# Combine weights of the experts: spread over the partitions by DMA through DRAM instead of by TensorE, with the weighing moved to the next iteration

**Profiler page.** One profiled execution on the slowest core, in us unless ns is written; L12 is line 12 of the kernel. 1 busy time (PEld: TensorE's weight loads), 2 busy tenths in 40 slices (PEclk: granted clock), 3 DMA queues, 4 the chain that ended last, 5 costly groups with the idle time before them and its releaser, 6 DMA issues.

```text
span 216.2 us, 3759 instructions
## 1 busy us (share of the span) xinstructions
PE 198.9 (92%) x1128; PEld 163.2 (75%) x1128; DVE 172.9 (80%) x468; ACT 98.0 (45%) x202; POOL 108.6 (50%) x143
## 2 busy tenths in 40 slices
PE   7597799999799799999999799999997899999995
PEld 7564566757688569799877588898885888988894
DVE  5799999799869999994979999958799772734721
ACT  2573455362543293721633684504534344347600
POOL 6884887466336597653056894570346520008000
PEclk9969999999999999999999999999999699999999
DMA  5999511001002000000240000001000000010011
GB/s 175 382 375 311 168 21 55 2 24 53 0 6 68 0 3 0 0 3 26 84 134 0 0 0 0 0 24 49 24 0 3 0 3 27 6 67 0 0 46 54
DMA packets 9982, 11.86 MB, mean 55 GB/s; under 512 B 1136, under 2 KB 8432, under 8 KB 9968
## 3 DMA queue, kind: packets, MB, share of 16 engines
q1 hardware_dynamic: 9696, 11.43, 16.6%
q10 hardware_dynamic: 272, 0.26, 0.3%
HBM read 9.59 MB, written 2.10 MB: 54 GB/s over the span
## 4 chain that ended last, share of the span: by engine, by line
PE 45%; DVE 30%; ACT 10%; issue 8%; POOL 3%; DMA 2%; DVEq 1%; ACTq 1%; POOLq 0%
PE y_ps L307 7%; DVE z L764 6%; PE m_ps L281 6%; PE m_ps L283 5%; PE m_ps L282 5%; DVE z L747 5%; DVE st L717 4%; ACT xn L556 4%; DVE z L754 4%; PE y_ps L308 3%; DVE hw L869 3%; PE ob_ps L338 2%; ACT hh L583 2%; DMA x_sb<-x 2%; POOL rs L1002 2%
## 5 line engine op out<-in xcount | busy, mean ns | idle before, releaser
L307 PE MATMUL y_ps<-kv,toep 128*128 128x320 f32 x128 | 47.4, 452 | 2.9 <-DVE z L754 2.4
L764 DVE TENSOR_TENSOR z<-z 128x512 f32<-128x512 f32 x64 | 44.0, 693 | 0.1
L1028 POOL TENSOR_TENSOR z<-z 128x128 f32<-128x128 f32 x32 | 16.9, 527 | 51.9 <-DVE z L764 51.9
L1021 POOL TENSOR_TENSOR kv<-kx 128x512 f32<-128x512 f32 x32 | 33.8, 1060 | 0.0
L747 DVE TENSOR_TENSOR z<-y_ps,qx 128x320 f32<-128x320 f32 x64 | 30.8, 481 | 3.0 <-PE y_ps L308 2.9
L308 PEld LDWEIGHTS y_ps<-kv,toep 128*128 128x128 f32 x128 | 24.6, 192 | 10.5 <-issue 0.6
L583 ACT CAST hh<-hw 128x512 fp32r<-128x512 f32 x32 | 19.5, 625 | 28.4 <-DVE hw L869 28.4
L1039 POOL TENSOR_TENSOR hl<-hw,hh 128x512 fp32r<-128x512 f32 x16 | 22.2, 1407 | 19.4 <-ACT hh L583 19.4
L869 DVE TENSOR_TENSOR hw<-hg,ob_ps 128x512 f32<-128x512 f32 x32 | 21.3, 681 | 11.4 <-PE ob_ps L338 9.4
L308 PE MATMUL y_ps<-kv,toep 128*128 128x160 f32 x128 | 28.1, 302 | 0.0
L577 ACT ACTIVATE hg<-m_ps,b_sb 128x512 f32<-128x512 f32 x32 | 21.8, 694 | 13.5 <-PE m_ps L283 13.4
(11 more groups left out here) (140 smaller groups left out, 427.2 us busy)
## 6 DMA issues: line engine op xcount, KB each, us to landing
kx<-k SPq DMA_DIRECT2D x8, 384.0 KB, 3.2
toep<-ssm SPq DMA_DIRECT2D x4, 512.0 KB, 7.9
out<-x_sb SPq DMA_DIRECT2D x16, 128.0 KB, 1.7
x_sb<-x SPq DMA_DIRECT2D x1, 1024.0 KB, 11.7
hw<-w SPq DMA_DIRECT2D x2, 512.0 KB, 11.4
hg<-w SPq DMA_DIRECT2D x1, 1024.0 KB, 5.9
x_sb<-x SPq DMA_DIRECT2D x1, 512.0 KB, 6.5
x_sb<-x ACTq DMA_DIRECT2D x1, 256.0 KB, 3.3
```

Source lines behind the costliest of these rows:

```text
L307: nc.tensor.matmul(yp[:, 0:2 * n], toep[:, h, 0:P], k, start=True, stop=False)
L764: nc.vector.tensor_tensor(zz[:, :, 0:n], zz[:, :, 0:n], zz[:, :, n:2 * n], ALU.add).then_inc((fold1, fold2)[k], 1)
L1021: nc.gpsimd.tensor_tensor(dst, near, far, ALU.mult).then_inc(kv_ok, 1)
```

**Starting point.**

- measured time, median of 3 runs (range): 215.94 us (215.73 to 216.23)
- profiled execution: its time, and its span: 217.96 us, 216.2 us
- PE busy: 198.9 us (92%)
- DVE busy: 172.9 us (80%)
- ACT busy: 98.0 us (45%)
- POOL busy: 108.6 us (50%)
- chain that ended last: PE 45%, DVE 30%, ACT 10%, issue 8%, POOL 3%, DMA 2%
- DMA of kx, 384 KB each, issue to landing: 3.2 us (median of 8)
- DMA of the outputs, 128 KB each: 1.7 us (median of 16)
- repeat of an iteration (combine_T at 106.77 and at 152.74): 46.0 us

**Reference program.**

```python
x = x + xattn(ctx, ctx, layernorm(x), ssm_kernel, D, 8)   # 16 batches, 128 x 256
x = x + ffn(layernorm(x), w_gate, W1, b1, W2, b2)
# xattn, per head of 8 rows: kv = outer product of k and v over i, j; a causal convolution
# of kv along l with ssm_kernel, plus D * kv; then the sum over i with q
def ffn(x):                                # 2048 rows of 256, 8 experts, the top 2 count
    raw = softmax(x_flat @ w_gate)
    topk_w, topk_idx = top_k(raw, 2)
    topk_w = softmax(topk_w)
    combine = sum(one_hot(topk_idx, 8) * topk_w[..., None], axis=1)
    for e in range(8):
        h = gelu(x_flat @ W1[e] + b1[e], approximate=False)
        out = out + combine[:, e:e + 1] * (h @ W2[e] + b2[e])
    return out
```

**Change tried.** For the first three groups, ScalarE copies the eight rows of combine weights to `mix_sb`, a DMA writes them to DRAM, and four DMAs read two rows each to all 128 partitions of `spread_sb`, a ring of four rows of 512. VectorE weighs in place in `hx`, a ring of six, reading the weights from `spread_sb`. All eight weighings of such a group, with `high` and `low` behind them, stand in the next iteration. The last group keeps `spread` and its order. `xn` serves for both norms, and `pick` lies in the ring, so that the new tiles find room. The diff leaves out where small tiles and semaphores are declared and where the router names the tile of its result.

```diff
@@ -36,6 +36,9 @@
 CR = P
 WARM = 24
 CHUNKS = 4
+PAIRS = 4
+HX = 6
+MIX_ROW = P // 2
 QR = P // 4
 EPS = 1e-5
 
@@ -94,7 +96,6 @@
         mo2 = sb("mo2", [P, 7, GB])
         rs2 = sb("rs2", [P, GB])
         sh2 = sb("sh2", [P, GB])
-        xn2 = sb("xn2", [P, GB, L])
         xh = sb("xh", [P, NC, TOK], F32R)
         xl = sb("xl", [P, NC, TOK], F32R)
         lg_sb = sb("lg_sb", [P, GB, E])
@@ -117,19 +118,22 @@
         oh2 = sb("oh2", [P, GB, E])
         oh1w = sb("oh1w", [P, GB, E])
         oh2w = sb("oh2w", [P, GB, E])
-        comb = sb("comb", [P, GB, E])
         combh = sb("combh", [P, GB, E], F32R)
         comb2 = sb("comb2", [P, GB, 4, P // 4])
+        comb = comb2[:, :, 2, 0:E]
         cT = sb("cT", [P, TOK], F32R)
 
-        hg = sb("hg", [P, RING, TOK])
-        hw = sb("hw", [P, RING, TOK])
+        hx = sb("hx", [P, HX, TOK])
         hh = sb("hh", [P, E, TOK], F32R)
         hl = sb("hl", [P, E, TOK], F32R)
-
-        diag = hg[:].rearrange("p r (q l) -> p (r q) l", l=P)
-        w1_raw = hw[:].rearrange("p r (e i) -> p (r e) i", i=I).rearrange("p (c e) i -> p c e i", c=NC)
-        w2_raw = hg[:].rearrange("p r (e l) -> p (r e) l", l=L)
+        spread_sb = sb("spread_sb", [P, RING, TOK])
+        mix_sb = sb("mix_sb", [P, TOK])
+        mix = nc.dram_tensor("mix", (G - 1, E, TOK), F32).ap()
+
+        diag = hx[:, 0:RING].rearrange("p r (q l) -> p (r q) l", l=P)
+        w1_raw = spread_sb[:].rearrange("p r (e i) -> p (r e) i", i=I).rearrange("p (c e) i -> p c e i", c=NC)
+        w2_raw = hx[:, 0:RING].rearrange("p r (e l) -> p (r e) l", l=L)
+        pick = hx[:, RING:HX].rearrange("p r (e i) -> p (r e) i", i=P)
 
         y_ps = [pb(f"y_ps{i}") for i in range(2)]
         m1_ps = [pb(f"m1_ps{i}") for i in range(2)]
...
@@ -231,12 +238,28 @@
                 src = k_src[bass.ds(g, 1), :, hs].rearrange("g p h n -> p (g h) n")
                 sp.dma_start(kx[:, hs].rearrange("p h c b w -> p h (c b w)"), src).then_inc(kx_in[i], 16)
 
-            def next_k(g):
-
-                for i in range(2):
-                    sp.wait_ge(kv_ok, g * STEPS + (i + 1) * (STEPS // 2))
-                    sp.wait_ge(square_ok, g * STEPS + (i + 1) * (STEPS // 2))
-                    load_k(g + 1, i)
+            def next_k(g, i):
+
+                sp.wait_ge(kv_ok, g * STEPS + (i + 1) * (STEPS // 2))
+                sp.wait_ge(square_ok, g * STEPS + (i + 1) * (STEPS // 2))
+                load_k(g + 1, i)
+
+            def spread_mix(n):
+
+                sp.wait_ge(mix_ok, n + 1)
+                sp.dma_start(mix[n], mix_sb[MIX_ROW:MIX_ROW + E, :]).then_inc(mix_out, 16)
+                sp.wait_ge(mix_out, 16 * (n + 1))
+                if n == 0:
+                    sp.wait_ge(wl_ok, CHUNKS)
+
+            def spread_rows(n, i):
+
+                k = E // PAIRS
+                after(sp, hw_ok, n * E + (i - 1) * k)
+                row = mix[n, i * k:(i + 1) * k]
+                src = bass.AP(tensor=row.tensor, offset=row.offset, ap=[[0, P], [1, k * TOK]])
+                dst = spread_sb[:, i % 2 * k:(i % 2 + 1) * k].rearrange("p e t -> p (e t)")
+                sp.dma_start(dst, src).then_inc(spread_in[i], 16)
 
             def store(n):
 
@@ -262,10 +285,20 @@
             sp.dma_start(wg_sb[:], wgate.rearrange("(c p) e -> p c e", p=P)).then_inc(w_in, 16)
             sp.dma_start(b1_sb[:], b1t).then_inc(w_in, 16)
             sp.dma_start(b2_sb[:], b2).then_inc(w_in, 16)
-            next_k(0)
-            with nc.sync.Fori(1, G - 1) as g:
-                next_k(g)
-                store(g - 1)
+            next_k(0, 0)
+            next_k(0, 1)
+            for g in range(1, G):
+                if g < G - 1:
+                    next_k(g, 0)
+                if g > 1:
+                    store(g - 2)
+                spread_mix(g - 1)
+                spread_rows(g - 1, 0)
+                spread_rows(g - 1, 1)
+                if g < G - 1:
+                    next_k(g, 1)
+                spread_rows(g - 1, 2)
+                spread_rows(g - 1, 3)
             store(G - 2)
             store(G - 1)
             sp.wait_ge(stored, 16 * B)
@@ -346,8 +379,6 @@
                             pe.wait_ge(z_ok, (n + 1) * H)
                     elif t < 2:
                         pe.wait_ge(gelu_ok, n * E + 7 + t)
-                    else:
-                        pe.wait_ge(hw_ok, n * E + 5 + t)
                 if t == 0 and experts[-1] == E - 1:
                     pe.wait_ge(low_ok, 2)
                 o = (last_ps if last else down_ps)[t][:, 0:L]
@@ -383,7 +414,7 @@
                     pe.wait_ge(xn2_ok, g * GB + b + 1)
                     for c in range(NC):
                         t = nc.tensor.transpose(tr_ps[c][:, b * P:(b + 1) * P],
-                                                xn2[:, b, c * P:(c + 1) * P], ident[:])
+                                                xn[:, b, c * P:(c + 1) * P], ident[:])
                         if b == GB - 1:
                             t.then_inc(x2T_ps, 1)
 
@@ -450,30 +481,21 @@
                 up(0, 2)
                 combine_T(0)
                 up(0, 3)
-                pe.wait_ge(pick_ok, 1)
-                spread(0, 0)
-                spread(0, 1)
                 convolve(1, 5)
 
             def iteration(t, nxt):
 
                 n = t - 1
-                spread(n, 2)
                 up(n, 4)
                 convolve(t, 6)
-                spread(n, 3)
                 up(n, 5)
                 convolve(t, 7)
-                spread(n, 4)
                 up(n, 6)
-                spread(n, 5)
                 up(n, 7)
                 if nxt:
                     inputs_T(t + 1)
                     convolve(t + 1, 0)
                 attention_T(t, nxt)
-                spread(n, 6)
-                spread(n, 7)
                 if nxt:
                     convolve(t + 1, 1)
                 down(n, range(LOW_POOL))
@@ -502,10 +524,11 @@
                 up(t, 2)
                 combine_T(t)
                 up(t, 3)
-                spread(t, 0)
-                spread(t, 1)
                 if nxt:
                     convolve(t + 1, 5)
+                else:
+                    spread(t, 0)
+                    spread(t, 1)
 
             def last_group(n):
 
@@ -563,7 +586,7 @@
             def normed(g):
 
                 after(act, x2T_ps, g * NC)
-                norm(g, xn2, rs2, sh2, shift2, xn2_ok)
+                norm(g, xn, rs2, sh2, shift2, xn2_ok)
                 after(act, m1_ok, g * E)
                 for c in range(NC):
                     act.wait_ge(x2T_ps, g * NC + c + 1)
@@ -572,20 +595,25 @@
             def gelu(n, e):
 
                 act.wait_ge(m1_ok, n * E + e + 1)
-                if e >= RING:
-                    act.wait_ge(hw_ok, n * E + e - RING + 1)
-                nc.scalar.activation(hg[:, e % RING, :], m1_ps[e % 2][:], ACT.Gelu,
+                if e >= HX:
+                    act.wait_ge(hl_ok, n * LOW_POOL + e - HX + 1)
+                nc.scalar.activation(hx[:, e % HX, :], m1_ps[e % 2][:], ACT.Gelu,
                                      bias=b1_sb[:, e:e + 1], scale=1.0).then_inc(gelu_ok, 1)
 
             def high(n, e):
 
                 act.wait_ge(hw_ok, n * E + e + 1)
-                nc.scalar.copy(hh[:, e, :], hw[:, e % RING, :]).then_inc(hh_ok, 1)
-
-            def combine(n):
-
+                nc.scalar.copy(hh[:, e, :], hx[:, e % HX, :]).then_inc(hh_ok, 1)
+
+            def combine(n, last=False):
+
+                rows = slice(MIX_ROW, MIX_ROW + E)
+                if not last:
+                    after(act, mix_out, 16 * n)
                 act.wait_ge(cT_ps, n + 1)
-                nc.scalar.copy(cT[:], tr_ps[1][:]).then_inc(cT_ok, 1)
+                if not last:
+                    nc.scalar.copy(mix_sb[rows, :], tr_ps[1][rows, :]).then_inc(mix_ok, 1)
+                nc.scalar.copy(cT[0:MIX_ROW, :], tr_ps[1][0:MIX_ROW, :]).then_inc(cT_ok, 1)
 
             def router(n):
 
@@ -604,8 +632,10 @@
 
                 act.wait_ge(consts, 1)
                 nc.scalar.mul(nident[:], ident[:], -1.0).then_inc(nident_ok, 1)
+                for t in range(GB):
+                    nc.scalar.mul(cT[MIX_ROW:P, t * P:(t + 1) * P], ones[MIX_ROW:P, :], 0.0)
                 act.wait_ge(consts, 2)
-                nc.scalar.copy(pickr[:], pick[:]).then_inc(pick_ok, 1)
+                nc.scalar.copy(pickr[:], pick).then_inc(pick_ok, 1)
                 for s in range(RING):
                     square(0, s)
                 norm1(0)
@@ -640,22 +670,22 @@
                 combine(0)
                 square(1, 7)
                 gelu(0, 3)
-                high(0, 0)
-                high(0, 1)
 
             def iteration(t, nxt):
 
                 n = t - 1
                 gelu(n, 4)
+                if nxt:
+                    square(t + 1, 0)
                 gelu(n, 5)
-                if nxt:
-                    square(t + 1, 0)
```

(105 more changed lines are left out.)

**Predicted.** TensorE bounds the router half of an iteration, VectorE the half that weighs, norms and folds. Terms of about +0.9 us per full iteration, twice, and -0.4 us in the last gave +1.4 us: 217.3 us, range 214.4 to 219.4 us.

**Effect.** Slower: a run takes 4.6% more time than it did.

The changed kernel takes 226.09 us (median of 4 runs, 225.91 to 226.66), against 216.08 us before (215.73 to 216.87): a ratio of 1.0463, 95% interval 1.0427 to 1.0498. It is 10.0 us slower.

What follows compares the result with a forecast made beforehand.

Steps and rivals of the forecast that it cites:

- the price of the operand: Weighing reads SBUF instead of PSUM, so VectorE and GpSimd disturb each other: expected some 0.3 us per iteration.
- Moving two weighings into VectorE's half: Weighings 0 and 1, 0.68 us each, leave the router half for the weighing, norming and folding half: about +1.3 us.
- spreads gone: Eight spread matmuls per group go; only spreads 0 to 2 lie in the router half and chain: -0.7 us.
- a wait dropped: The wider ring drops a wait of about 0.3 us before weighing 6.
- GpSimd's low parts ahead of its folds: GpSimd does its first two low parts before the folds that attention_T waits for: about +0.3 us.
- the freed TensorE: Last iteration, chain through the transposes of attention_T behind the folds: -0.4 us counted for TensorE being freed.
- The transfers: Store and 512 KB spread take an estimated 6 us from combine; attend 5 and 6 cover that.

**Why the prediction was wrong.**

It forecast 217.3 us with 219.4 as the upper bound; the kernel took 226.09 us. The direction was right, and one term of the sum was far too small.

**The main cause.** A weighing is VectorE's product of an expert's hidden rows with their combine weights. If it reads both from SBUF and starts while GpSimd works on 128 columns or more, it ends only after GpSimd's instruction; if it reads the weights from PSUM, it doesn't wait. Weighings with a PSUM operand took 672 to 690 ns, in the changed kernel with an SBUF operand 677 to 1756. With the operand put back to PSUM, and order and DMAs left as changed, the kernel took 218.31 us: 7.8 of the 10.0 us are gone. With the operand alone moved to SBUF in the old order it took 221.98 us, 5.6 more than before.

| weighing reads | old order | new order, with the DMAs |
|---|---|---|
| PSUM | 216.34 us | 218.31 us |
| SBUF | 221.98 us | 226.09 us |

The order (with the DMAs, and without the 24 spreads on TensorE) costs 2.0 us by itself and the operand 5.6, together 7.6; the change that has both costs 10.0 (the changed kernel was measured in another session, beside 216.08 us for the kernel before). The two strengthen each other: the new order puts weighings 2 and 3 next to GpSimd's first two low parts (its 128x512 subtractions that make the second part of a float32 number), 2.62 us for the pair against 1.27 from PSUM. With these low parts cut to 8 columns the pair took 1.55 us and the kernel 221.14.

**The step that failed: the price of the operand.** The prediction saw that VectorE and GpSimd disturb each other when both read SBUF, and put 0.3 us on it in each of the two full iterations. It measured (226.09 - 218.31) / 3 = 2.6 us per iteration over all three. The traces agree: with the SBUF operand the iterations took 2.6, 2.5 and 2.4 us longer than with PSUM in the same order. The 24 weighings themselves account for most of it: at a mean of 945 ns instead of 680 they took 6.4 us more.

The forecast took its price from the low parts that VectorE makes, also with all operands in SBUF. Two of its 16 instances took 939 and 943 ns, the others 678 to 693, since only these two started while GpSimd worked on a fold. The trace of before held a better measure, VectorE's own fold of 128x512 (a sum of two halves in the attention, both from SBUF), which takes 0.68 us alone. VectorE and GpSimd, before (start us, us):

```profile
113.79 1.11 DVE L764 TENSOR_TENSOR z<-z 128x512 f32<-128x512 f32 x1
...
113.31 1.04 POOL L1021 TENSOR_TENSOR kv<-kx 128x512 f32<-128x512 f32 x1
```

This fold started during GpSimd's product of 128x512 and ended 0.55 us after it; another, at 159.83, started during a low part and took 1.26 us. So the bound for an SBUF operand is not the worst case of an instruction elsewhere; it is the GpSimd instruction during which the weighing will start, 1.27 to 1.45 us for a low part in the second iteration of the change. Weighing 2 began 0.24 us into a low part (124.19 to 125.64) and ended 0.55 us after it, at 126.19, 1.76 us in all. Of the 24 weighings 13 were held in this way and took 0.94 us or more.

The Trainium skill, page "SBUF — State Buffer", section "Who interferes with whom", says that a VectorE instruction with two SBUF inputs contends with a GpSimd instruction that reads SBUF, and that one with at most one SBUF input, outside the 2-port perf modes, doesn't. The Trainium skill, page "SBUF — State Buffer", section "SBUF: two separate sides", calls the shared port pair an exclusive lock that the first to start holds for the whole instruction. By that, weighing 2 would wait for the end of the low part and then run, and the trace agrees: 125.64 is the end of the low part and 126.19 that of the weighing. The weighings from PSUM beside low parts of the same length agree as well, 673 to 690 ns. One kind of instruction does not agree with a lock for the whole instruction: GpSimd's power of 128x4 reads SBUF and lasts 1.39 us, and the three weighings from SBUF that began 1.03 to 1.04 us into it took 0.68 us.

**Moving two weighings into VectorE's half: the direction right, the size not settled, and one term right by luck.** The sum for the order, without the disturbance, was -0.7 (spreads gone) + 1.3 (weighings moved) - 0.3 (a wait dropped) + 0.3 (GpSimd's low parts ahead of its folds) = +0.6 us per full iteration and -0.4 in the last, +0.8 us in all. With the operand in PSUM the new order cost 2.0 us by the medians (interval of the ratio 1.0056 to 1.0149, that is 1.2 to 3.2 us). The traces show less. From one set of transposes of the combine weights to the next, the three iterations took 46.19, 45.97 and 39.02 us before, and 46.23, 46.83 and 38.70 in the new order with PSUM: 0.6 us in all. The profiled execution of before was 1.9 us above its median, so the traces don't decide between 0.6 and 2.0.

In the second iteration the stretch up to the first norm's statistics, which lost one weighing, took 10.23 us before (106.61 to 116.84) and 9.94 in the new order with PSUM (105.78 to 115.72). From there to the statistics of the second norm, with five weighings instead of four, it was 11.63 us before and 12.71. The remaining stretch to the next transposes is 24.1 to 24.2 us in both. In the change the three took 10.21, 14.93 and 24.2 us, so the operand's price in this iteration lies between the two norms, 2.2 of its 2.5 us.

The luck is in the last iteration. There the forecast counted on the freed TensorE, but the stretch up to the transposes of `attention_T` grew by 0.35 us; these eight transposes then took 1.10 us instead of 1.97, as TensorE had a granted clock of 1.00 in them and of 0.50 in the trace of before.

**TensorE's 24 spreads: not measured by themselves.** The forecast held them to be worth little, because five of eight stood in TensorE's pauses. No run takes the spreads out alone. The runs show that without them, and with the weights still read from PSUM, the kernel was not faster but 2.0 us slower.

**The transfers: right.** The forecast was about 6 us from the combine weights to their spread, and no wait for it. From the rows of the change it is an estimated 5.9 us: the transposes of the weights end at 109.55, the first spread is issued at 111.70, and one of 512 KB lands 3.7 us (median) after issue. No weighing waits for it. With almost no bytes moved the kernel took 225.22 us, with an interval that overlaps that of the full transfers. The loads of kx took 5.3 us to land instead of 3.2, and nothing waited for them.

**What stays open.** Whether the new order with a PSUM operand costs 2.0 us or less is not settled, and neither is how it divides between the moved weighings, GpSimd's low parts ahead of the folds, the DMAs and TensorE's clock: between the two norms the chain of that kernel ran over TensorE at a granted clock of 0.72 (122 to 128 us), while VectorE was busy 5.73 of these 6 us. Why the 128x4 power holds no weighing is open too.

**What to carry to other kernels.**

Before an operand goes from PSUM to SBUF, look at what GpSimd does at the time: a VectorE instruction with both inputs in SBUF can last until the end of the GpSimd instruction during which it starts, and most of its own time more (0.55 of 0.68 us here). Price it by what is left of that instruction, and count how many such pairs stand in the chain. The trace of before can hold such a pair already. A large busy share doesn't say what work is worth: TensorE had the largest (92%), and with 24 of its matmuls gone and the weights still read from PSUM the kernel was 2.0 us slower.

**What the runs showed of the hardware.**

- The wait goes both ways: where the weighing started first, the fold was held. GpSimd's fold of 128x128 took 0.46 us where VectorE let it alone and 0.84 to 0.90 beside the weighings from SBUF (125.60 and 128.45); in the new order with a PSUM operand it was 0.46 again at those places (122.17 and 123.85).
- TensorE's granted clock fell behind the lengthened pause. In the stretch 125 to 131 of the changed kernel it was 0.78 of full speed on average, a part of the time at 1.2 instead of 2.4 GHz, after 2.5 us in which TensorE waited for the first norm; the eight transposes took 2.17 us (1.66 before) and the two matmuls behind them 1.28 (0.80 before). Nothing was lost by it here, since the next transposes waited 1.8 us for GpSimd's folds. It fell at the same place with the PSUM operand too (0.72 in 122 to 128).
- In the last iteration the clock cost time, since the eight transposes of `attention_T` stand in the chain. They took 1.97 us at a granted clock of 0.50 in the change, after TensorE had waited 5.50 us, and 1.10 us at 1.00 in the new order with PSUM, after 3.86 us; from their start to the next norm's statistics it was 3.34 against 2.63 us. So 0.7 of the operand's 7.8 us came by way of the clock. Before, they took 1.97 us at 0.50 after a wait of only 2.19 us, so the length of this wait alone doesn't tell the clock.
- Writing eight rows of 2 KB to DRAM and having them back on 128 partitions took about 5.2 us: the store was issued at 110.25, the first spread at 111.70 and landed 3.7 us (median) later. This is an estimate from these rows.
